# Probabilities of batches 1 to 3 turned in 32x32 squares by VectorE and an exchange through DRAM, in place of TensorE transposes

### What is the reference?

```python
def reference(x, ctx, g_xattn, g_ffn, Wq, bq, Wk, bk, weight, gamma, beta, ln_weight, ln_bias):
    def xattn(z, ctx):                      # (4, 512, 512), (4, 512, 256)
        query = einsum('bnc,dc->bnd', ctx, Wq) + bq
        key = einsum('bnc,dc->bnd', ctx, Wk) + bk
        attention = softmax(einsum('bnd,bmd->bnm', query, key), axis=-1)
        return einsum('bln,bmn->blm', z, attention)
    def ffn(x):
        xn = layernorm(x) * ln_weight + ln_bias
        out = einsum('bsk,ok->bso', xn, sign(weight))
        return out * max(abs(weight)) * gamma + beta
    x = x + tanh(g_xattn[0]) * xattn(layernorm(x), ctx)
    return x + tanh(g_ffn[0]) * ffn(x)
```

### What was edited?

For batches 1 to 3 the TensorE transposes of the probabilities are gone. VectorE transposes each normalised tile in 32x32 squares into `w_raw` (free once the weights are read), SyncE writes this to a DRAM buffer and reads it back with the squares at their places in `pt_raw` (which lies in `ctx_hi`), in two halves, and ScalarE and VectorE make `pt_hi` and `pt_lo` from there, 128x1024 at a time. A score tile of these batches takes every fourth query in place of 128 adjoining ones. `ln_w` is copied into the PSUM bank `ps_turn[1]` and read there by `centre`; the turned ffn tiles take three other banks. The order of work is new on every engine. GpSimd's `back` has the same operations in another order, and is left out below, as is the prologue, where `scores(1, 0)` and `scores(1, 1)` now precede `attend(0, 0)`.

```diff
+        A = P // SQ
+        blocks = w_raw[:, :, :].rearrange("p k n -> p (k n)").rearrange("p (c k j t) -> p c k t j", c=A, k=KN, t=T)
+        block_rows = w_raw[:, :, :].rearrange("p k n -> p (k n)").rearrange("p (c k m) -> p c k m", c=A, k=KN)
+        pt_raw = ctx_hi[:, 0:2, :, :].rearrange("p b k l -> p (b k) l").bitcast(f32)\
+                     .rearrange("p a (k m) -> p a k m", k=KN)
+        swap = nc.dram_tensor("prob_swap", (B - 1, A, SQ, A, KN, P), f32, kind="Internal").ap()
...
+        ffn_turn_bank = (ps_turn[0], ps_score[0], ps_score[1], ps_turn[0])
...
+            def turn_by_dram(b):
+
+                sp.wait_ge(blocks_done, T * b)
+                for h, ks in enumerate(pairs):
+                    sp.dma_start(swap[b - 1].rearrange("a i c k m -> (a i) c k m")[:, :, ks, :],
+                                 block_rows[:, :, ks, :]).then_inc(swap_out[b - 1][h], 16)
+                for h, ks in enumerate(pairs):
+                    sp.wait_ge(swap_out[b - 1][h], 16)
+                    if b > 1:
+                        sp.wait_ge(pt_lo_done, T + 2 * (b - 2) + h + 1)
+                    sp.dma_start(pt_raw[:, :, ks, :], swap[b - 1].rearrange("a i c k m -> (i c) a k m")[:, :, ks, :])\
+                      .then_inc(swap_back[b - 1][h], 16)
...
+            load_next(0, 1)
+            load_next(0, 2)
+            turn_by_dram(1)
+            load_next(0, T - 1)
+            load_next(1, 0)
             store(0, 0)
-            for b in range(1, B - 1):
-                store(b - 1, 1)
-                load_next(b, 0)
-                store(b - 1, 2)
-                load_next(b, 1)
-                store(b - 1, T - 1)
-                for t in range(2, T):
-                    load_next(b, t)
-                store(b, 0)
-            for t in range(1, T):
-                store(B - 2, t)
+            load_next(1, 1)
+            store(0, 1)
+            store(0, 2)
+            load_next(1, 2)
+            turn_by_dram(2)
+            load_next(1, 3)
+            store(0, 3)
+            store(1, 0)
+            store(1, 1)
+            load_next(2, 0)
+            load_next(2, 1)
+            store(1, 2)
+            load_next(2, 2)
+            load_next(2, 3)
+            turn_by_dram(3)
+            store(1, 3)
+            store(2, 0)
+            store(2, 1)
+            store(2, 2)
+            store(2, 3)
...
-                    mm = pe.matmul(score_bank(b, t)[:, :], lhs[:, b, t * P:(t + 1) * P], rhs[:, b, :],
+                    queries = lhs[:, b, t * P:(t + 1) * P] if is_first(b) else \
+                        lhs[:, b, :].rearrange("p (m t) -> p t m", t=T)[:, t, :]
+                    mm = pe.matmul(score_bank(b, t)[:, :], queries, rhs[:, b, :],
                                    start=(i == 0), stop=(i == 2))
                 mm.then_inc(score_ready, 1)
 
...
             def turn_ffn(b, t):
 
                 pe.wait_ge(zw_done, T * b + t + 1)
-                turn(ps_turn[t % 2], zw[:, t, :], zt_ready)
+                if t in (1, 2):
+                    pe.wait_ge(exp_done, min(T * (b + 1) + t + 2, T * B))
+                elif T * b + t > 0:
+                    pe.wait_ge(zt_lo_done, T * b + (0, None, None, 1)[t])
+                turn(ffn_turn_bank[t], zw[:, t, :], zt_ready)
...
+                        if t == 0 and not is_first(b) and i != 1 and k % 2 == 0:
+                            pe.wait_ge((pt_hi_done, None, pt_lo_done)[i], T + 2 * (b - 1) + k // 2 + 1)
                         mm = pe.matmul(ps_y[t % 2][:, :], lhs[:, t, k, :], rhs[:, k, :],
...
             def back(b):
-
-                if is_first(b):
-                    scores(b + 1, 0)
+                scores(b + 1, 2)
+
                 attend(b, 1)
                 if is_first(b):
                     sum_bias()
-                scores(b + 1, 1)
+                scores(b + 1, 3)
                 turn_ffn(b, 0)
                 attend(b, 2)
-                turn_ffn(b, 1)
                 if is_first(b):
                     spread_max()
-                scores(b + 1, 2)
-                scores(b + 1, 3)
+                attend(b, 3)
+                turn_ffn(b, 1)
                 feed(b, 0)
-                attend(b, 3)
                 turn_ffn(b, 2)
-                turn_prob(b + 1, 0)
-                turn_prob(b + 1, 1)
-                turn_prob(b + 1, 2)
                 feed(b, 1)
-                turn_prob(b + 1, 3)
-                feed(b, 2)
                 turn_ffn(b, 3)
                 if b + 2 < B:
-                    pe.wait_ge(pt_hi_done, T * (b + 1) + 1)
-                    pe.wait_ge(pt_lo_done, T * (b + 1) + 1)
                     scores(b + 2, 0)
+                feed(b, 2)
+                if b + 2 < B:
+                    scores(b + 2, 1)
+                feed(b, 3)
                 attend(b + 1, 0)
-                feed(b, 3)
...
             def exps(b, t):
+                if b == 1:
+                    act.wait_ge(pt_ready, t + 1)
+                elif b > 1:
+                    act.wait_ge(blocks_done, T * (b - 2) + t + 1)
...
+            def swapped_prob_hi(b, h):
+                if h == 0:
+                    act.wait_ge(y_ready, T * b)
+                act.wait_ge(swap_back[b - 1][h], 16)
+                nc.scalar.activation(pt_hi[:, pairs[h], :].rearrange("p k (a m) -> p k a m", a=A),
+                                     pt_raw[:, :, pairs[h], :].rearrange("p a k m -> p k a m"), ACT.Copy)\
                          .then_inc(pt_hi_done, 1)
 
...
             def turned_ffn_hi(b, t):
                 act.wait_ge(zt_ready, T * b + t + 1)
+                if T * b + t >= 2:
+                    act.wait_ge(ffn_ready, T * b + t)
...
             def back(b):
-                exps(b + 1, 0)
-                stats_x(b + 1, 0)
                 if is_first(b):
                     act.wait_ge(ffn_ready, 1)
                     nc.scalar.activation(shift_h[:, :], ps_ffn[0][:, :], ACT.Copy).then_inc(ffn_evac, 1)
-                exps(b + 1, 1)
-                normalise(b + 1, 0)
+                exps(b + 1, 2)
+                stats_x(b + 1, 0)
+                exps(b + 1, 3)
+                square_x1(b, 0)
+                normalise(b + 1, 2)
+                square_x1(b, 1)
+                normalise(b + 1, 3)
                 turned_ffn_hi(b, 0)
-                square_x1(b, 0)
-                normalise(b + 1, 1)
+                split_xt(b + 1, 0)
+                stats_x(b + 1, 1)
                 turned_ffn_hi(b, 1)
-                square_x1(b, 1)
-                stats_x(b + 1, 1)
-                exps(b + 1, 2)
-                exps(b + 1, 3)
-                normalise(b + 1, 2)
-                normalise(b + 1, 3)
-                split_xt(b + 1, 0)
+                square_x1(b, 2)
+                square_x1(b, 3)
                 turned_ffn_hi(b, 2)
-                turned_prob_hi(b + 1, 0)
-                turned_prob_hi(b + 1, 1)
-                turned_prob_hi(b + 1, 2)
-                square_x1(b, 2)
-                turned_prob_hi(b + 1, 3)
-                square_x1(b, 3)
                 split_xt(b + 1, 1)
+                turned_ffn_hi(b, 3)
                 split_xt(b + 1, 2)
-                turned_ffn_hi(b, 3)
-                bias_x(b + 1, (0, 1))
+                swapped_prob_hi(b + 1, 0)
+                if b + 2 < B:
+                    exps(b + 2, 0)
+                swapped_prob_hi(b + 1, 1)
                 split_xt(b + 1, 3)
-                bias_x(b + 1, (2, 3))
+                if b + 2 < B:
+                    exps(b + 2, 1)
+                bias_x(b + 1, (0,))
+                bias_x(b + 1, (1,))
+                bias_x(b + 1, (2,))
+                if b + 2 < B:
+                    normalise(b + 2, 0)
+                if b + 2 < B:
+                    normalise(b + 2, 1)
+                bias_x(b + 1, (3,))
...
+            act.wait_ge(ln_w_in, 16)
+            act.wait_ge(proj_lo, 8)
+            nc.scalar.activation(ps_turn[1][:, :], ln_w[:, :], ACT.Copy).then_inc(ln_w_moved, 1)
...
             def centre(b, t):
                 dve.wait_ge(mean2_done, T * b + t + 1)
                 nc.vector.scalar_tensor_tensor(out=zw[:, t, :], in0=x1_buf[b % 2][:, t, :], scalar=neg_mean2[:, t:t + 1],
-                                               in1=ln_w[:, :], op0=ALU.add, op1=ALU.mult)\
+                                               in1=ps_turn[1][:, :], op0=ALU.add, op1=ALU.mult)\
                          .then_inc(zw_done, 1)
 
-            def turned_prob_lo(b, t):
-                dve.wait_ge(pt_hi_done, T * b + t + 1)
+            def square_blocks(b, t):
+                dve.wait_ge(prob_done, T * b + t + 1)
+                if b > 1:
+                    for h in range(2):
+                        dve.wait_ge(swap_out[b - 2][h], 16)
+                nc.vector.transpose(blocks[:, :, :, t, :], prob[:, t, :].rearrange("p (k i c) -> p c k i", k=KN, c=A))\
+                         .then_inc(blocks_done, 1)
+
```

(174 more changed lines are left out.)

53 lines of the change are left out of this document (25 added, 28 removed).

### Where does the old version spend its time?

How to read it: one execution, slowest core, us unless ns; L and a number is a source line. 1 busy time by engine, 2 the same in 40 slices (tenths; PEclk the granted TensorE clock), 3 DMA queues, 4 the chain that set the end, 5 groups by cost and what they waited for, 6 DMA issues and landing times.

```text
span 121.7 us, 1899 instructions
## 1 busy us (share of the span) xinstructions
PE 117.5 (97%) x568; PEld 95.4 (78%) x568; DVE 94.9 (78%) x190; ACT 85.8 (71%) x183; POOL 96.5 (79%) x111
## 2 busy tenths in 40 slices
PE   7999999999999999999999999999999999999980
PEld 6478888888887988878889888878888888888870
DVE  0178989987996995699957992998859948988991
ACT  3454899999999979267998794469997972245200
POOL 2249999929079989999985999994748999999970
PEclk9999999999999999999999999999999999999999
DMA  3999699743562320027761302557000013220045
GB/s 104 338 337 342 195 404 370 257 143 107 137 187 108 96 76 5 3 104 270 270 218 32 140 5 86 169 176 240 18 0 5 5 57 115 86 86 0 0 153 192
DMA packets 10109, 17.15 MB, mean 141 GB/s; under 512 B 1522, under 2 KB 2036, under 8 KB 10100
## 3 DMA queue, kind: packets, MB, share of 16 engines
q1 hardware_dynamic: 9808, 16.78, 40.4%
q10 hardware_dynamic: 292, 0.26, 0.7%
HBM read 12.59 MB, written 4.19 MB: 138 GB/s over the span
## 4 chain that ended last, share of the span: by engine, by line
PE 96%; DVE 2%; issue 0%
PE ps_y L446 37%; PE ps_ffn L459 23%; PE ps_score L381 7%; PE ps_turn L413 6%; PE ps_score L413 3%; PE ps_score L536 3%; PE ps_y L413 3%; PE ps_ffn L348 2%; PE ps_turn L333 2%; PE ps_y L404 2%; PE ps_ffn L404 2%; PE ps_score L390 1%; PE ps_turn L381 1%; PE ps_y L528 1%; PE ps_ffn L475 1%; PE ps_ffn L357 1%
## 5 line engine op out<-in xcount | busy, mean ns | idle before, releaser
L951 POOL TENSOR_TENSOR xt_lo<-xt_raw,xt_hi 128x512 fp32r<-128x512 f32 x16 | 22.0, 1380 | 5.6 <-ACT xt_hi L587 3.2
L446 PE MATMUL ps_y<-pt_hi,xt_hi 128*128 128x512 f32 x64 | 18.0, 402 | 0.0
L446 PE MATMUL ps_y<-pt_hi,xt_lo 128*128 128x512 f32 x64 | 17.5, 395 | 0.0
L446 PE MATMUL ps_y<-pt_lo,xt_hi 128*128 128x512 f32 x64 | 17.5, 395 | 0.0
L459 PE MATMUL ps_ffn<-w_sign,zt_hi 128*128 128x512 f32 x60 | 17.2, 408 | 0.0
L459 PE MATMUL ps_ffn<-w_sign,zt_lo 128*128 128x512 f32 x60 | 16.5, 396 | 0.0
L575 ACT ACTIVATE prob<-ps_score,neg_max 128x512 f32<-128x512 f32 x14 | 9.5, 681 | 9.9 <-DVE neg_max L723 9.9
L446 PEld LDWEIGHTS ps_y<-pt_hi,xt_lo 128*128 128x128 f32 x64 | 12.0, 188 | 2.9
L446 PEld LDWEIGHTS ps_y<-pt_lo,xt_hi 128*128 128x128 f32 x64 | 12.0, 188 | 2.9
L790 DVE SCALAR_TENSOR_TENSOR ffn<-ps_ffn,rstd,gain 128x512 f32<-128x512 f32 x14 | 10.4, 745 | 4.6 <-PE ps_ffn L459 3.1
L446 PEld LDWEIGHTS ps_y<-pt_hi,xt_hi 128*128 128x128 f32 x64 | 11.7, 188 | 2.4
(11 more groups left out here) (192 smaller groups left out, 273.3 us busy)
## 6 DMA issues: line engine op xcount, KB each, us to landing
xt_raw<-in_x_t_dram SPq DMA_DIRECT2D x16, 256.0 KB, 2.9
ctx_sb<-in_ctx_t_dram SPq DMA_DIRECT2D x8, 256.0 KB, 5.1
x_sb<-in_x_dram SPq DMA_DIRECT2D x8, 256.0 KB, 4.6
ctx_sb<-in_x_dram SPq DMA_DIRECT2D x8, 256.0 KB, 5.7
out_dram<-x SPq DMA_DIRECT2D x8, 256.0 KB, 2.0
out_dram<-ctx_sb SPq DMA_DIRECT2D x7, 256.0 KB, 2.0
w_raw<-in_weight_t_dram SPq DMA_DIRECT2D x4, 256.0 KB, 6.9
ln_w<-in_ln_weight_dram SPq DMA_DIRECT2D x1, 256.0 KB, 5.8
```

The costliest lines, as they stand in the source:

```text
L446: mm = pe.matmul(ps_y[t % 2][:, :], lhs[:, t, k, :], rhs[:, k, :], start=(k == 0 and i == 0), stop=(k == KN - 1 and i == 2))
L951: nc.gpsimd.tensor_tensor(xt_lo[:, t, :, :], xt_raw[:, t, :, :], xt_hi[:, t, :, :].bitcast(f32), ALU.subtract).then_inc(xt_lo_done, 1)
```

### How fast was the old version?

| | before |
|---|---|
| median of 3 runs | 122.8 us (122.55 to 123.7) |
| span of the profiled execution | 121.7 us |
| TensorE matmul busy | 117.5 us (97%) |
| TensorE weight load busy | 95.4 us (78%) |
| VectorE busy | 94.9 us (78%) |
| ScalarE busy | 85.8 us (71%) |
| GpSimd busy | 96.5 us (79%) |
| DMA moved | 17.15 MB, mean 141 GB/s |
| granted TensorE clock | 1.00 in every stage |

### Did it help?

Slower: a run takes 5.8% more time than it did.

The changed kernel takes 130.4 us, median of four runs (129.4 to 134.6), against 122.8 us: ratio 1.058, 95% interval 1.050 to 1.066. It is slower, where 118.6 us was forecast.

The account below looks back on a forecast made before the run. The prediction took TensorE to bound every stage touched, busy 117.5 of 121.7 us. Its sum was 122.8 - 4.9 = 117.9 us, plus 0.7 us for partial waits: 118.6 us, range 116.8 to 121.6.

Parts of the forecast that it names:

- the 0.7 us for partial waits: TensorE behind each batch's third attention tile: cover exceeds the exchange by 2 to 3 us; 0.7 us added, mostly first batch.
- 48 transposes leave TensorE, and 4.9 us with them: TensorE, batches 1 to 3: 16 transposes fewer in each, twelve tiles of four at 0.41 us, worth 4.9 us.
- All that is added hides, since VectorE is busy for only 99 of 118 us: Added work lies off TensorE; VectorE stands near 99 of 118 us, fuller but with room.
- 0.75 us for a pass of squares: VectorE: twelve passes at 0.75 us each, if like another pass of 512 columns, some 9 us in all.
- 6 to 7 us for write and read, 2 to 3 us for rounding, in some 12 us of TensorE work behind the third attention tile: Exchange: two DMA steps at 3 us each, then rounding, covered by TensorE's work with 2 to 3 us to spare.
- Slower by way of the strided score weights, 0.1 us a matmul, and late exchanges: 36 score matmuls cost 3.6 us more, three batches wait 1.5 us each: 126.0 us; chance of slower by over 1% 0.09.

Follow-up runs that it names:

- the kernel with short squares: Changed kernel with each square pass doing one 32-wide block, real exchange, ScalarE's wait for the ffn weights moved back to the sign: ratio 0.990, 122.4 us.
- the runs with the early exchange: Changed kernel, exchange carrying the constant sign matrix without waiting for squares: ratio 1.044; with ScalarE's wait for the weights also moved back: 1.016.

### Why was the prediction wrong?

It forecast 118.6 us, a gain, and the kernel became slower: 130.4 against 122.8 us, ratio 1.058. The main cause is the VectorE passes that turn the probabilities in squares. They stand in VectorE's queue ahead of the DMA exchange and of the low half of the first ffn tile, and TensorE ends up waiting for both. With each of the twelve passes cut from 1.13 to 0.23 us and all bytes of the exchange kept, the ratio to the kernel before fell from 1.041 to 0.990, 6.2 us (both with ScalarE's early wait for the ffn weights moved back to where the weights are needed). The long DMA round trip is the second link of the same chain: with full squares, an exchange that need not wait for them saved 3.0 us (1.041 to 1.016), with short squares none (0.990 and 0.992). The two shares overlap and are not to be added.

The term of the sum that failed is the 0.7 us for partial waits: in the profiled execution TensorE's idle time grew by 10.6 us, from 4.2 to 14.8. Its waits for the turned probabilities were 1.6, 3.0 and 2.2 us in batches 1, 2 and 3.

Point by point:

- **48 transposes leave TensorE, and 4.9 us with them.** Nearly so. At full clock throughout, in the kernel with short squares, the turns of the probabilities took 1.7 us from start to start where they had taken 6.3, which is 4.6 us less. TensorE's busy time fell by 3.5 us only (117.5 to 114.0), as the attention tiles took 0.8 us more and the scores 0.2. That kernel's idle time was 7.8 us, 3.4 of them for the probabilities, and its ratio was 0.990. In the changed kernel the busy time did not fall at all (118.0 us), for which see the clock below.
- **All that is added hides, since VectorE is busy for only 99 of 118 us.** This is the step that failed. VectorE's total came out as said (99.6 us), and told nothing. In batch 2 the four squares, with `centre` and the addition of y between them, run from 62.1 to 67.7 us without a gap, and only then can the exchange begin and the low half of the ffn tile be made. The latter made TensorE wait 1.5 us in batch 0 of the changed kernel; in the runs with the early exchange 2.0 us there and 0.8 us in the next batch.
- **0.75 us for a pass of squares.** It took 1.13 us. The passes read and write at a stride of four f32, 16 bytes. The Trainium skill, page "SBUF — State Buffer", section "Door 1: The DMA port swizzle", says that SBUF is organised in lines of 16 bytes and that each access which crosses to a new line pays a penalty. At a stride of four f32 each access lies in a line of its own, by which the pass should cost more; the trace agrees in direction, 1.13 against 0.68 us for other passes over 512 elements, but no run here had squares without the stride.
- **6 to 7 us for write and read, 2 to 3 us for rounding, in some 12 us of TensorE work behind the third attention tile.** The cover was there, and what had to fit under it was too long. In batch 2 TensorE had 13.7 us of work from the end of that tile (64.4 us) to the need (78.1 us). The last square ended 3.3 us after the tile, a delay that the prediction had at nothing; write and read took 12.3 us, from the issue of the write to the landing of the second half (10.8 and 10.3 in the other two batches); the rounding took 1.1. That is 16.7 us, 3.0 more than the cover, which is the wait. 512 KB alone took 3.5 to 4.0 us a step; with two halves it was 4.2 to 4.9 us for the write and 4.9 to 7.5 us for the read, the longest where loads of the next batch run on the same DMA engines. The Trainium skill, page "DMA: Bandwidth & Descriptors", section "Anatomy of one DMA — SWDGE (gpsimd) path", gives about 2.0 us plus bytes over 436 GB/s for one DMA of another issue path; an estimate by it is 3.2 us for 512 KB and 4.4 us for both halves in flight, and the steps here without such loads, 3.5 to 4.0 and 4.2 to 4.9 us, are near it.
- **The clock was left out.** It was 1.00 in every stage before. In the changed kernel it fell to 0.5 for some microseconds at two idle stretches of TensorE. At the 3.0 us wait in batch 2 it fell within the wait; behind it four matmuls took 1.71 us in place of 0.93, and from 81.1 to 86.9 us the work of about 3.0 us took 5.7. Behind the 1.9 us wait in the prologue, fourteen matmuls took 4.9 us, and 3.4 without that wait. These 4.2 us are why the busy time did not fall. By an estimate from the mean clocks (what is missing to 1, times the span) the clock took 0.6, 1.7, 2.5 and 5.8 us in the four executions, of spans 127.6, 127.9, 129.4 and 132.8 us: that is much of their spread, and in the last, the profiled one, about half as much as the waits.
- **The prologue was not read.** ScalarE's wait for the ffn weights was put in front of normalising the last probabilities of batch 0, and TensorE waited 1.9 us for them. With the wait moved back to the sign, where the weights are first needed, the ratio fell by 0.017, about 2 us.
- **Slower by way of the strided score weights, 0.1 us a matmul, and late exchanges**, which the prediction had as the way to the other side: the second half was right in kind (three late exchanges, 6.9 us in place of 4.5), the first was not. The weight loads of the scores did get longer, 187 to 190 ns before and 309 to 319 ns after, but a score's second and third matmul still start 0.24 us apart; only the first of a tile lost up to 0.2 us. From start to start all score matmuls took 11.7 us before and 11.9 us in the kernel with short squares, 0.2 us more where 3.6 were feared. TensorE's weight loads by group, before and then in the kernel with short squares:

```profile
L381 PEld LDWEIGHTS ps_score<-k_hi,q_hi 128*128 128x128 f32 x12 | 2.3, 188 | 0.3
```

```profile
L423 PEld LDWEIGHTS ps_score<-k_hi,q_lo 128*128 128x128 f32 x12 | 3.7, 309 | 0.0
```

What stays open: with full and real squares, the shares of their length and of their place in the queue were not separated. No run kept the squares and moved the low half of the ffn tile ahead of them. The waits for the probabilities that stay with short squares, 3.4 us with the real exchange and 2.7 us with the early one, are put down to the exchange and to the loads behind it from the traces only. How much of each saving is the clock's was not measured by itself.

### What carries over to other kernels?

Work taken from the bounding engine pays only if its replacement, laid out as a chain with the durations of the rows, ends before the need; the busy share of the engine that takes it over says nothing on that. Start that chain where the added work ends in its engine's queue, list what else stands behind it there, and count a DMA step at its time with all that is in flight beside it, not at that of a lone store. Where the clock was full throughout, an idle stretch of TensorE can cost nearly as much again in slower matmuls: here one of 3.0 us cost 2.7 us more and one of 1.9 us 1.5 us, while behind one of 2.2 us the clock stayed at 1.00.

### What was not expected of the hardware?

- VectorE's 32x32 transpose of 128x512 f32, at a stride of 16 bytes on both sides: 1.13 us; of 128x32, read without the stride and written with it: 0.23 us.
- Weights read at that stride: 309 to 319 ns a load instead of 188, mostly hidden behind matmuls that start 0.24 us apart.
- The granted clock fell to 0.5 at some idle stretches of TensorE and not at others. In the changed kernel it fell at 3.0 us (batch 2) and behind 1.9 us (prologue), and not at 2.2 us (batch 3). A wait of 2.0 us in batch 0 was followed by 0.5 in the run with the early exchange, and not in the one that also had the weights' wait moved back.
- Subtracting one 128x1024 SBUF tile from another took 1.19 to 1.25 us in four of six passes of the changed kernel, and 1.69 and 2.37 us in the two behind the waits for the second half in batches 2 and 3. All six took about 1.2 us with short squares, and also with full squares and the early exchange. The cause stays open.
